# Four graph layers on eight cores: by-partition inputs, shorter layers 0 to 2, an early run of matmuls on zeros, and attention weights of the last two graphs exponentiated after the turn

**Profile.** One profiled execution on the slowest core, in us unless ns is written; L12 is line 12 of the kernel. 1 busy time (PEld: TensorE's weight loads), 2 busy tenths in 40 slices (PEclk: granted clock), 3 DMA queues, 4 the chain that ended last, 5 costly groups with the idle time before them and its releaser, 6 DMA issues.

```text
span 159.6 us, 3151 instructions; the slowest of 8 cores (158.4 to 159.6 us)
## 1 busy us (share of the span) xinstructions
PE 136.2 (85%) x1041; PEld 114.0 (71%) x1041; DVE 114.7 (72%) x386; ACT 106.6 (67%) x252; POOL 55.3 (35%) x84
## 2 busy tenths in 40 slices
PE   0289797799899999999999999999999679888830
PEld 0258384688788888899889889899978549477410
DVE  5004548379988589878888478888679997999541
ACT  3212527596366187999999789899959986399300
POOL 0150572659214510023015402222001299991202
PEclk9999999999999999999999999999999995999995
DMA  2899991000000000000000000001000000100001
GB/s 55 227 312 328 312 277 38 2 6 0 0 0 4 0 0 0 0 6 2 0 4 0 0 0 6 0 2 33 4 0 0 4 0 0 33 6 0 25 10 33
DMA packets 5808, 6.90 MB, mean 43 GB/s; under 512 B 416, under 2 KB 5408, under 8 KB 5664
## 3 DMA queue, kind: packets, MB, share of 16 engines
q1 hardware_dynamic: 5792, 6.70, 14.1%
HBM read 6.18 MB, written 0.52 MB: 42 GB/s over the span
## 4 chain that ended last, share of the span: by engine, by line
PE 67%; ACT 11%; DVE 10%; issue 6%; DMA 2%; POOL 2%; POOLq 0%; SPq 0%; DVEq 0%; ACTq 0%
PE layer_bank_b L1305 11%; PE turn_bank L1439 8%; PE score_bank L1419 5%; PE att_bank L1459 4%; ACT weights L559 4%; PE turn_bank L1240 3%; PE score_bank L1229 2%; PE node_bank L1207 2%; PE node_bank L1255 2%; DMA xT_in<-in_xT 2%; PE node_bank L1270 2%; PE node_bank L1263 2%; PE layer_bank_a L1336 2%; PE layer_bank_b L1201 2%; PE score_bank L1228 1%
## 5 line engine op out<-in xcount | busy, mean ns | idle before, releaser
L559 ACT ACTIVATE weights<-weights,lowest 128x256 f32<-128x256 f32 x64 | 28.3, 502 | 2.9 <-DVE lowest L996 2.9
L297 POOL TENSOR_SCALAR var_eps<-moments 128x2 f32<-128x2 f32 x16 | 4.2, 263 | 50.1 <-DVE moments L811 49.8
L1439 PE MATMUL turn_bank<-consts,weights 128*128 128x128 f32 x112 | 18.1, 286 | 1.7 <-ACT weightsT L567 0.9
L996 DVE CUSTOM_DVE_ANT_0 weights<-score_bank,mask 128x256 f32<-128x256 f32 x44 | 16.3, 419 | 2.8 <-PE score_bank L1419 2.5
L1439 PEld LDWEIGHTS turn_bank<-consts,weights 128*128 128x128 f32 x112 | 12.9, 145 | 5.0 <-issue 3.9
L551 ACT ACTIVATE score_bank<-adj_in,minus_we 128x512 f32<-128x512 f32 x22 | 15.0, 690 | 1.2 <-DVE lowest L996 1.2
L567 ACT ACTIVATE weightsT<-turn_bank 128x512 f32<-128x512 f32 x20 | 11.9, 595 | 1.5 <-PE turn_bank L1439 1.4
L299 POOL TENSOR_TENSOR rstd<-var_eps,minus_half 128x2 f32<-128x2 f32 x16 | 11.8, 737 | 1.3
L329 POOL TENSOR_TENSOR edge<-edge,mask 128x512 f32<-128x512 f32 x10 | 11.6, 1161 | 0.8
L358 POOL TENSOR_TENSOR n_plus_x<-nT,x2T 128x256 f32<-128x256 f32 x4 | 3.4, 858 | 23.3 <-ACT nT L518 23.3
L1305 PE MATMUL layer_bank_b<-c_lo,conv_hi 128*128 128x256 f32 x68 | 10.1, 292 | 0.3 <-DVE c_lo L893 0.3
(11 more groups left out here) (223 smaller groups left out, 408.2 us busy)
## 6 DMA issues: line engine op xcount, KB each, us to landing
weightsT<-in_conv SPq DMA_DIRECT2D x1, 1088.0 KB, 11.1
adj_in<-in_adj SPq DMA_DIRECT2D x4, 256.0 KB, 7.3
adjT_in<-in_adjT SPq DMA_DIRECT2D x4, 256.0 KB, 7.4
consts<-in_packed SPq DMA_DIRECT2D x1, 960.0 KB, 9.5
consts<-in_packed SPq DMA_DIRECT2D x1, 576.0 KB, 8.2
xT_in<-in_xT SPq DMA_DIRECT2D x4, 128.0 KB, 7.1
x_in<-in_x SPq DMA_DIRECT2D x4, 128.0 KB, 7.2
out<-result SPq DMA_DIRECT2D x4, 128.0 KB, 1.8
```

The lines of the kernel that those rows point to most:

```text
L297: pool.tensor_scalar(shifted, var, eps, None, ALU.add).then_inc(shifted_ready, 1)
L559: act.activation(cols, cols, ACT.Exp, bias=lowest[:, h, t:t + 1], scale=-1.0).then_inc(ready["weight"], 1)
L996: dve.tensor_tensor_reduce(out=weights[:, h % GH, cols], in0=score_bank(a, h)[:, cols], in1=bias[:, cols], scale=1.0, scalar=HUGE, op0=ALU ...
L1439: last = pe.transpose(turn_bank(a, h)[:, k * N + t * P:k * N + (t + 1) * P], weights[:, h % GH, t * N + k * P:t * N + (k + 1) * P], const( ...
```

**Old kernel.**

| what | before |
|---|---|
| median time of 3 runs | 161.7 us (161.44 to 162.11) |
| profiled execution, span of the slowest core | 159.6 us |
| PE busy (matmul) | 136.2 us (85%) |
| PEld / DVE / ACT / POOL busy | 114.0 / 114.7 / 106.6 / 55.3 us |
| chain that ended last: PE / ACT / DVE / issue | 67% / 11% / 10% / 6% |
| PE busy in 16 to 28 us, 28 to 60 us, 60 to 115 us | 9.94, 29.29, 54.79 us |
| PE busy in 115 to 125 us | 9.67 us |
| attention exponentials (L559), whole run | 64 x 502 ns = 28.3 us of ACT |
| VectorE copies of turned banks (L1005), whole run | 12 x 689 ns = 8.3 us, 9 of them for graphs 2 and 3 |
| input traffic | 6.18 MB read, most of it by 28 us |

**Task.**

```python
def L0(x, adj):                                   # gated hom/het layer
    norm = jnp.power(jnp.sum(adj, -1) + 1e-06, -0.5)[..., None]
    f_hom = (adj @ ((x @ theta) * norm)) * norm
    gate = sigmoid(x @ W_t + b_t)
    return elu(gate * f_hom + (1.0 - gate) * (x @ W_h))
def L1(x, adj):                                   # GIN
    h = (1.0 + eps) * x + adj @ x
    return relu(h @ W1 + b1) @ W2 + b2
def L2(x, mask):                                  # 17-tap convolution, neighbours by distance, GRU
    h = relu(bn1(conv1(x)))
    x_conv = relu(bn2(conv2_17_taps(h)) + x)
    s = x @ w_se.T + b_se
    A = exp(-squared_distances(s, s)) * mask
    x_nmp = A @ relu(x @ w_msg.T + b_msg)
    ...                                           # r, z, n gates of a GRU cell
    return (1.0 - z) * n + z * x
def L3(h, edge, adj_mask):                        # 8 heads of 16
    scores = q @ k.T / sqrt(16) + edge * W_e[head]
    scores = where(adj_mask, scores, -inf)
    return softmax(scores) @ v @ W_o.T
x = layernorm(x + L0(x, adj)); x = layernorm(x + L1(x, adj))
x = layernorm(x + L2(x, adj)); x = layernorm(x + L3(x, adj, adj))
```

**Patch.** For every input and the output, rows are laid out by partition in HBM, so that a partition's part is one piece; the order of the loads changes, and the split constants come in three pieces. The biases of the gate and of the messages come from a two-row rounded pair by one matmul each, into the bank. In layer 1 the (1 + eps) term is put on the diagonal blocks of the adjacency by GpSimd, and the transposes of x1, its copy and the sum on VectorE are gone; the convolution's bias, the neighbour product and the masks are on GpSimd. Sixteen bf16 matmuls on zeros stand ahead of the first projection. For graphs 2 and 3 the turn takes the raw scores; two further matmuls add minus the row minimum to the turned bank, and one exponential on ScalarE reads the bank into `weightsT`; VectorE copies no bank of these graphs. The order of calls on all engines is changed (not shown but for the loads and the first matmuls).

```diff
-DVE_KEEPS = ((3, 7), (3, 7), (1, 3, 5, 7), (1, 3, 5, 7))
+FUSED = range(2, BATCH)
+DVE_KEEPS = tuple(() if a in FUSED else (3, 7) for a in range(BATCH))
...
-                load("adj", adj_in[:, g], adj[g].rearrange("(t p) m -> p t m", p=P), g)
+                load("adj", adj_in[:, g].rearrange("p t m -> p (t m)"), adj[g], g)
...
-                load("x", x_in[:, g], x[g].rearrange("(t p) d -> p t d", p=P), g)
...
+                load("x", x_in[:, g].rearrange("p t d -> p (t d)"), x[g], g)
...
+            load_xT(0)
             load_adj(0)
             load_adjT(0)
+            load_rows()
...
-            load_graph(1)
+            load_xT(1)
+            load_adj(1)
+            load_adjT(1)
+            load_x(1)
...
-            load_graph(2)
-            load_consts(SPLIT_START, TOTAL, "split_const")
-            sp.dma_start(conv2_w, conv2).then_inc(ready["conv2_loaded"], 16)
-            load_graph(3)
+            load_xT(2)
+            load_adj(2)
+            load_split(0)
+            load_adjT(2)
+            load_x(2)
+            load_conv2()
+            load_split(1)
+            load_xT(3)
+            load_adj(3)
+            load_adjT(3)
+            load_x(3)
+            load_split(2)
...
-                sp.dma_start(out[g].rearrange("(t p) d -> p t d", p=P), result[:, g]).then_inc(ready["stored"], 16)
+                sp.dma_start(out[g], result[:, g].rearrange("p t d -> p (t d)")).then_inc(ready["stored"], 16)
...
+            def self_loops(g):
+
+                pool.wait_ge(ready["eps_ident"], 1)
+                pool.wait_ge(loaded["adjT"][g], 16)
+                wait(pool, "agg1", g - 1)
+                for k in range(T):
+                    pool.tensor_tensor(adj_diag[:, g % 2, k], adjT_in[:, g, k, k * P:(k + 1) * P], eps_ident[:], ALU.add).then_inc(ready["adj_diag"], 1)
...
+            def masks(n):
+
+                if n > 1:
+                    pool.wait_ge(ready["shifted"], T * HEADS * (n - 1))
+                    wait(pool, "edge", sum(b < n - 1 for b, _ in EDGED))
+                pool.wait_ge(loaded["adj"][n], 16)
+                pool.tensor_scalar(mask[:, n % 2], adj_in[:, n].rearrange("p t m -> p (t m)"), 0.0, MASKED,
+                                   ALU.is_equal, ALU.mult).then_inc(ready["mask"], 1)
...
+            def near_edges(n):
+
+                pool.wait_ge(ready["near"], n + 1)
+                pool.wait_ge(loaded["adjT"][n], 16)
+                wait(pool, "nmp_p", n)
+                pool.tensor_tensor(nearT[:], near[:], adjT_in[:, n].rearrange("p t n -> p (t n)"), ALU.mult).then_inc(ready["nearT"], 1)
...
+            def residual_conv(n):
+
+                if n == 0:
+                    pool.wait_ge(ready["setup_dve"], 1)
+                pool.wait_ge(ready["x2T"], n + 1)
+                wait(pool, "conv_sum", n - 1)
+                pool.tensor_scalar(x2T_bias[:, n % 2], x2T[:, n % 2], bn_bias[:, 1:2], 1.0, ALU.add, ALU.mult).then_inc(ready["x2T_bias"], 1)
...
-            def gru_sum(n):
-
-                pool.wait_ge(ready["nT"], n + 1)
-                wait(pool, "y2T", n)
-                pool.tensor_tensor(n_plus_x[:], nT[:], x2T[:, n % 2], ALU.add).then_inc(ready["n_plus_x"], 1)
...
             def messages(n):
-                act.wait_ge(ready["msg_pre"], n + 1)
-                act.activation(msg[:], msg_pre[:], ACT.Relu).then_inc(ready["msg"], 1)
+                act.wait_ge(ready["msg_p"], n + 1)
+                act.activation(msg[:], la[:, 0:N].rearrange("p (t d) -> p t d", t=T), ACT.Relu).then_inc(ready["msg"], 1)
...
             def conv_out(n):
                 act.wait_ge(ready["conv_sum"], n + 1)
-                act.activation(convT_hi[:], conv_sum[:], ACT.Relu, bias=bn_bias[:, 1:2]).then_inc(ready["convT_hi"], 1)
-                act.activation(convT[:], conv_sum[:], ACT.Relu, bias=bn_bias[:, 1:2]).then_inc(ready["convT"], 1)
+                act.activation(convT_hi[:], conv_sum[:], ACT.Relu).then_inc(ready["convT_hi"], 1)
...
             def keep_turned(a, h):
 
...
-                act.activation(weightsT[:, h], turn_bank(a, h)[:], ACT.Copy).then_inc(ready["weightT_act"], 1)
+                if a in FUSED:
+                    act.activation(weightsT[:, h], turn_bank(a, h)[:], ACT.Exp, scale=-1.0).then_inc(ready["weightT_act"], 1)
+                else:
+                    act.activation(weightsT[:, h], turn_bank(a, h)[:], ACT.Copy).then_inc(ready["weightT_act"], 1)
 
...
-            def masks(n):
-
...
-            def gin_sum(n):
-
...
-
             def gin_out(n):
                 dve.wait_ge(ready["out1_p"], n + 1)
...
-            def message_bias(n):
-                dve.wait_ge(ready["msg_p"], n + 1)
-                dve.tensor_tensor(msg_pre[:], la[:, 0:N].rearrange("p (t d) -> p t d", t=T), row("bmsg_row"), ALU.add).then_inc(ready["msg_pre"], 1)
...
-            def keep_near(n):
-                dve.wait_ge(ready["near"], n + 1)
-                dve.wait_ge(loaded["adjT"][n], 16)
-                dve.tensor_tensor(nearT[:], near[:], adjT_in[:, n].rearrange("p t n -> p (t n)"), ALU.mult).then_inc(ready["nearT"], 1)
...
                 dve.wait_ge(ready["conv2_p"], n + 1)
-                dve.scalar_tensor_tensor(out=conv_sum[:], in0=lb[:, 0:N], scalar=bn_scale[:, 1:2], in1=x2T[:, n % 2], op0=ALU.mult,
+                dve.wait_ge(ready["x2T_bias"], n + 1)
+                dve.scalar_tensor_tensor(out=conv_sum[:], in0=lb[:, 0:N], scalar=bn_scale[:, 1:2], in1=x2T_bias[:, n % 2], op0=ALU.mult,
                                          op1=ALU.add).then_inc(ready["conv_sum"], 1)
 
...
                 dve.wait_ge(ready["convT_hi"], n + 1)
-                dve.tensor_tensor(convT_lo[:], convT[:], convT_hi[:].bitcast(F32), ALU.subtract).then_inc(ready["convT_lo"], 1)
+                dve.scalar_tensor_tensor(out=convT_lo[:], in0=conv_sum[:], scalar=0.0, in1=convT_hi[:].bitcast(F32), op0=ALU.max,
+                                         op1=ALU.subtract).then_inc(ready["convT_lo"], 1)
 
             def split_nmpT(n):
...
 
                 dve.wait_ge(ready["x_less_n"], n + 1)
                 dve.wait_ge(ready["z_tanh"], n + 1)
-                dve.scalar_tensor_tensor(out=z_part[:], in0=z_tanh[:], scalar=1.0, in1=x_less_n[:], op0=ALU.add,
+                dve.scalar_tensor_tensor(out=z_part[:], in0=z_tanh[:], scalar=-1.0, in1=x_less_n[:], op0=ALU.add,
                                          op1=ALU.mult).then_inc(ready["z_part"], 1)
                 dve.wait_ge(ready["z_part"], n + 1)
-                dve.wait_ge(ready["n_plus_x"], n + 1)
                 wait(dve, "y2_p", n)
-                dve.scalar_tensor_tensor(out=y2T[:], in0=z_part[:], scalar=0.5, in1=n_plus_x[:], op0=ALU.mult,
+                dve.scalar_tensor_tensor(out=y2T[:], in0=z_part[:], scalar=0.25, in1=x2T[:, n % 2], op0=ALU.mult,
                                          op1=ALU.add).then_inc(ready["y2T"], 1)
 
             def enter_moments(a):
...
                     bias = mask[:, a % 2]
                 dve.wait_ge(ready["score_p"], HEADS * a + h + 1)
                 wait(dve, "turned_p", HEADS * a + h + 1 - GH)
+                wait(dve, "turned_p", HEADS * (a - 1) + h + 1)
                 for t in range(T):
                     cols = slice(t * N, (t + 1) * N)
                     dve.tensor_tensor_reduce(out=weights[:, h % GH, cols], in0=score_bank(a, h)[:, cols], in1=bias[:, cols], scale=1.0, scalar=HUGE,
...
+            def warm(count):
+
+                pe.wait_ge(ready["idle"], 1)
+                for _ in range(count):
+                    pe.matmul(lc[:], idle[:, 0:P], idle[:], start=True, stop=True)
+
             def project_hom(g):
...
             def project_het(g):
 
-                pe.wait_ge(ready["ones"], 1)
-                pe.wait_ge(ready["w0_het"], 16)
+                if g == 0:
+                    pe.wait_ge(ready["row_pair"], 1)
+                    pe.wait_ge(ready["w0_het"], 16)
                 pe.wait_ge(loaded["xT"][g], 16)
                 wait(pe, "het", g - 1)
                 wait(pe, "gate_tanh", g - 1)
+                by_tile = het_bank(g)[:].rearrange("p (t c) -> p t c", t=T)
+                pe.matmul(by_tile[:, :, D:2 * D], minus_ones[:], row_pair[:, 0:D].rearrange("p (o d) -> p o d", o=1).broadcast_to([2, T, D]),
+                          start=True, stop=True)
                 for t in range(T):
                     lo = t * 2 * D
-                    pe.matmul(het_bank(g)[:, lo + D:lo + 2 * D], ones[:], const("bt_row")[0:1], start=True, stop=True)
                     last = pe.matmul(het_bank(g)[:, lo:lo + 2 * D], xT_in[:, g, t * P:(t + 1) * P], const("w0", D, 2 * D),
                                      start=False, stop=True, skip_group_check=True)
                 last.then_inc(ready["het_p"], 1)
...
                     pe.wait_ge(ready["x2T"], n)
                 elif n > 1:
                     pe.wait_ge(ready["v_one"], n - 1)
```

(142 more changed lines are left out.)

488 lines of the change are left out of this document (234 added, 254 removed).

**Effect.** Faster: a run takes 3.0% less time than it did.

The changed kernel takes 156.68 us (156.56 to 157.1, 4 runs) against 161.72 us (161.44 to 162.11), a ratio of 0.970 (95% interval 0.9678 to 0.9723): 5.0 us faster.

The account below looks back on a forecast made before the run. TensorE was taken to bound the kernel from 28 to 125 us, chained heads after. Gains of 3, 3.5 and 0.5 us sum to 7; half a microsecond held back gives 155.2 us, range 151.5 to 159.5 us.

Parts of the forecast that it names:

- Late: From 125 us: ScalarE loses 16 us, VectorE about 6; two added matmuls per turn cost TensorE 4 us; net 0.5 us off.
- the idle time: From 125 to 146 us: TensorE's 3.4 us without work, counted on to help pay for the added matmuls.
- The slow clock: TensorE granted 0.85 of its clock in the first ten us from 125 us, counted on to help pay for added matmuls.
- Front: Before 28 us: matmuls on zeros and smaller bias cut first gate projection from 3.8 to 1.4 us; about 3 us off.
- Middle: TensorE-bound stretch, 28 to 125 us: three gate projections, layer-1 transposes and less VectorE and ScalarE work; 3.5 us off.
- closed gaps: In the TensorE-bound stretch, 28 to 125 us: less VectorE and ScalarE work closes perhaps 1.5 us of TensorE gaps.
- The other side: Graph 2's turns wait for one bank, GpSimd delays edge tiles and layer norms: about 163.5 us; slower by over 0.5%: 0.07.

**Why the prediction came out right in total and wrong in one term.**

The change brings 5.0 us (156.68 against 161.72 us), and 155.2 us with 151.5 to 159.5 us had been forecast. **Main cause: the new front and layers 0 to 2 (biases, layer 1, loads and their order, order of calls), and not the fused turn.** The changed kernel up to graph 2's second pair of scores, with the tail of the kernel before, took 157.19 us, 3.9 us less than the 161.09 beside it; the new tail on the old front took 160.28 us, 0.8 us less. The gate biases and the layer-1 work make up some 2.4 of the 3.9 us.

- *Late: the added matmuls cost about what the freed engines give, 0.5 us off.* Right in size. The exchanged tail, fused turn and order of calls together, gave 0.8 us. The two matmuls take 0.24 us a turn, 3.8 us for 16. Of what was to pay for them the idle time was there: TensorE of the slowest core was idle for 3.4 us of 125 to 146 us and is now for 2.0. The slow clock was not, but on one core: core 3 was granted 0.85 of it in 125 to 135 us, the seven others all of it. (ScalarE lost 32 exponentials, 16 us, but took over eight copies of 0.60 us, 4.8 us, which the forecast left out. VectorE lost eight copies of 0.69 us, 5.5 us; the nine of the table ahead of the prediction were one too many, and the sum did not use them.)
- *Front: 3 us off, by the faster pace that the matmuls on zeros bring and the smaller bias.* The mechanism was right, and so was its size where it acts: the first aggregation ends at 11.0 us instead of 14.0. **The step that failed is to count these 3 us as reaching the end beside the middle's 3.5.** Taking the matmuls on zeros out of the changed kernel left its time as it was (ratio to before 0.967 and 0.970), though put alone into the kernel before they brought 2.4 us.
- *Middle: gate biases, layer-1 transposes and closed gaps, 3.5 us off.* (Its terms, 2.1, 0.8 and 1.5 us less 0.5 us for the messages, add up to 3.9.) About right for the work, which was 2.4 of them: with the gate biases, the first one too, and layer 1 of the kernel before put back, the changed kernel took 159.31 us beside a before of 161.64, so that some 2.4 us (1.3 either way) of its gain went. The closed gaps did not come: between 28 and 60 us TensorE of the slowest core is idle for 2.3 us where it was for 2.7. The small gaps are gone, and one wait of 2.2 us has opened.
- So front and middle were set at 6.5 us and gave 3.9. In the changed kernel that wait costs about as much as is missing, 2.1 of 2.6 us. When the first convolution starts, TensorE is 3.9 us ahead (core 0); then VectorE, whose operations take 1.4 to 1.75 us instead of 0.47 beside GpSimd's subtractions, is late with a distance factor. TensorE stands for 2.2 us, and on five of the eight cores runs at 0.63 to 0.85 of the clock in 36 to 40 us. On core 4, the slowest, the lead fell from 3.8 to 1.7 us in this stretch, on core 0, which kept its clock, from 3.9 to 3.4 us. With GpSimd's subtractions cut short in that stretch the operations took 0.42 to 0.47 us, the wait was gone, and the kernel took 155.01 us, ratio 0.957 against 0.970: 2.1 us (1.1 either way). The Trainium skill says of GpSimd (GPSIMD Engine Reference, section Key points) that it shares its interfaces to on-chip memory (SBUF) with VectorE, with contention for VectorE instructions in a 2-port mode or with two inputs there. This trace agrees: the three slowed operations all read two tiles in on-chip memory. Later, beside GpSimd's sum of edge and mask, an operation with two such inputs (`r_hn`) took 1.38 us instead of 0.42, while one with an input in a bank (a head's scores and edge) kept its 0.42 us. Each held operation finished 0.3 us behind the end of one GpSimd instruction, so what it loses is the length of that instruction (1.2 to 1.7 us here) and not a factor of its own time.
- This contention is not new: before the change `gated` took 1.79 us on the chain as well, and TensorE waited 0.7 us for the factor where it now waits 2.2. That the wait grew because work that used to fill the stretch is done earlier or gone is likely but not shown. The subtractions were cut short only in the changed kernel, so how much of the 2.1 us the kernel before would have gained too is open.
- What the wait for graph 2's input at 14.75 us costs stays open. With that projection moved further back layer 1 began 1.8 us earlier and the kernel took 156.92 us, no less than the changed one; but seven cores were then granted only 0.66 of the clock in 14 to 24 us (0.83 or more in the changed kernel), so the run did not remove the slow pace. On cores 0, 2 and 3 the matmuls on zeros gained nothing up to the convolution: without them these cores kept their clock from 16 to 28 us, with them they were granted 0.62 to 0.65 of it in one window of 4 us, and they began the convolution at 30.9 to 31.6 us without and at 31.2 to 31.9 us with them.
- *The other side: turns stall at one bank, and GpSimd is late with its tiles, 163.5 us.* Neither came. In 113 to 146 us TensorE of the slowest core waits 0.4 us for an emptied bank and 0.4 us for a row minimum, and GpSimd's first edge tiles of graph 3 are made ahead of the layer norm they used to follow.

Open: how the 3.9 us divide between work, order and loads beyond the 2.4 us measured with wide scatter and from two executions, and the cost of the fused turn apart from its order of calls. Both runs that changed the turn alone took longer (166.12 and 171.29 us) through stalls in their own orders.

**What to carry to other kernels.**

Follow an early gain to the next wait of the engine that it frees before adding it to gains further on: here the lead that the matmuls on zeros bring was worth nothing in one kernel and 2.4 us in another. In a kernel of fixed, interleaved streams test a part by exchanging whole stretches with the order that belongs to them; changing a part inside a foreign order measured the order, by 5 and 15 us. Where GpSimd works beside VectorE, look at what VectorE does in that stretch, for it may pay more than GpSimd saves: here three operations took 4.6 us instead of 1.4.

**What the hardware showed that I had not expected.**

- VectorE operations on 128x256 with two inputs in on-chip memory took 1.40 to 1.75 us beside GpSimd's subtraction and 0.42 to 0.47 us without it: each ended 0.3 us behind one GpSimd instruction. An operation with one input in a bank took 0.42 us beside GpSimd's sum of two tiles as well as without it.
- The mask of 128x512 takes 2.0 us on GpSimd (x4, 8.0 us) where VectorE had taken 0.42 us, and the neighbour product 1.3 us instead of 0.68.
- The same wait of 2.2 us left the granted clock at 1.00 on core 0 and at 0.72 to 0.85 on core 4. From there to the neighbour sum core 4 took 1.5 us longer, and at the end the cores lie 2.4 us apart (152.4 to 154.8 us), of which the slowest sets the time.
- Packets went from 5808 to 4052 with one piece for each partition, and a 256 KB adjacency landed in 7.3 us as before.
